# Fills of the attention passes' fronts split between DVE and POOL, and one bias load moved

## What was changed

In `load_all` the zeros are filled by POOL instead of DVE, in the same block as the loads. This helper is also used by the scan pass. In the window passes the ones (PSUM, PR, rows of XN, OT and XN2, `one`) go from a block of their own behind the loads into the block of the loads, on DVE; `eps` goes there too. What must follow the zeros stays in the second block: the two columns of VB and the rows of PICK. The first bias of the MLP gets its own buffer `hrow`, so that it is loaded with the other weights; `brow` shrinks from 384 to 288 columns, and the block that loaded the bias later is gone.

```diff
 def load_all(nc, name, pairs, zeros=(), ones=(), values=()):
...
+            @block.gpsimd
+            def _(pool):
+                for t in zeros:
+                    pool.memset(t, 0.0)
+
             @block.vector
             def _(dve):
-                for t in zeros:
-                    dve.memset(t, 0.0)
                 for t in ones:
                     dve.memset(t, 1.0)
                 for t, v in values:
...
-        rawq = sb("rawq", [C, 3 * C]); brow = sb("brow", [128, HID])
+        rawq = sb("rawq", [C, 3 * C]); brow = sb("brow", [128, 3 * C])
...
-            raw1 = sb("raw1", [C, HID]); W1 = sb("W1", [128, HID]); W2 = sb("W2", [128, HB, C + 1])
+            raw1 = sb("raw1", [C, HID]); hrow = sb("hrow", [128, HID]); W1 = sb("W1", [128, HID]); W2 = sb("W2", [128, HB, C + 1])
...
-        pad_ones = [PS[:], PR[:], XN[C:C + 1], OT[C:C + 1], VB[0:TOK, :, :, :, 2 * HD], VB[HALF:SPAN, :, :, :, 2 * HD + 1]]
-        if mlp:
-            pad_ones += [XN2[C:C + 1], one[:]]
+        ones = [PS[:], PR[:], XN[C:C + 1], OT[C:C + 1]] + ([XN2[C:C + 1], one[:]] if mlp else [])
+        sum_columns = [VB[0:TOK, :, :, :, 2 * HD], VB[HALF:SPAN, :, :, :, 2 * HD + 1]]
...
-            loads += [(raw1[:], p["fc1_w"]), (fc2row[:, 0:C], row(p["fc2_b"])), ...]
+            loads += [(raw1[:], p["fc1_w"]), (hrow[C:C + 1, :], row(p["fc1_b"])), (fc2row[:, 0:C], row(p["fc2_b"])), ...]
...
-        load_all(nc, kind, loads, zeros=zeros, values=[(J[:], 1.0 / C), (PICK[:], 0.0)] if mlp else [])
+        load_all(nc, kind, loads, zeros=zeros, ones=ones, values=[(J[:], 1.0 / C), (PICK[:], 0.0), (eps[:], EPS)] if mlp else [])
         with nc.Block() as block:
             @block.vector
             def _(dve):
-                for t in pad_ones:
+                for t in sum_columns:
                     dve.memset(t, 1.0)
                 if mlp:
-
-                    dve.memset(eps[:], EPS)
                     for g in range(C // NORM_ROWS):
                         dve.memset(PICK[NORM_ROWS * g:NORM_ROWS * g + 1], 1.0)
...
-            load_all(nc, kind + "c", [(brow[C:C + 1, 0:HID], row(p["fc1_b"]))])
             centre_outputs(nc, kind + "_fc2_out", [W2[:, j] for j in range(HB)], fc2row[:], fc2b[:], one[:], PS[:, 3, :])
-            fold_affine(nc, kind + "_fc1", raw1[:], brow[C:C + 1, :], gb[:, 2:3], gb[:, 3:4], PS[:, 2, :], [(W1[0:C + 1, :], lambda t: t)])
+            fold_affine(nc, kind + "_fc1", raw1[:], hrow[C:C + 1, :], gb[:, 2:3], gb[:, 3:4], PS[:, 2, :], [(W1[0:C + 1, :], lambda t: t)])
```

More of the change, by code:

```diff
@@ L788, in window_pass @@
             loads += [(gb[:, i:i + 1], column(p[n])) for i, n in enumerate(("g1", "b1", "g2", "b2"))]
-            loads += [(raw1[:], p["fc1_w"]), (fc2row[:, 0:C], row(p["fc2_b"])), (W2[:, :, 0:C], p["fc2_w"].rearrange("(j h) n -> h j n", j=HB))]
+            loads += [(raw1[:], p["fc1_w"]), (hrow[C:C + 1, :], row(p["fc1_b"])), (fc2row[:, 0:C], row(p["fc2_b"])), (W2[:, :, 0:C], p["fc2_w"].rearrange("(j h) n -> h j n", j=HB))]
         if kind == "L1":
```

## The program it belongs to

```python
xn = layernorm(x, g1, b1); shift by 3, cut into 7x7 windows
q, k, v = split(xn @ w_qkv + b_qkv)            # 6 heads of 16
p = softmax(q @ k.T * scale)
x = x + unshift((p @ v) @ w_proj + b_proj)
h2 = layernorm(x, g2, b2)
x = x + gelu(h2 @ w_fc1 + b_fc1) @ w_fc2 + b_fc2   # w_fc1 is 96x384, b_fc1 has 384 values
```

## Where the time went without the edit

| | |
|---|---|
| median of 3 runs | 11228.43 us (11223.51 to 11228.84) |
| profiled execution, own time | 11222.26 us |
| its span | 11220.5 us |
| mean granted TensorE clock | 0.977 |
| PE busy | 10679.5 us, 95% |
| DVE, ACT, POOL busy | 7580.4 (68%), 7550.8 (67%), 5850.2 us (52%) |
| a POOL COPY of 96x392, mean | 593 ns |
| first DVE fill of the fronts of L1, L2, L3 | at 1767.1, 5659.0, 7766.1 us |

### One profiled run, no edit

How to read it: one execution, slowest core, us unless ns; L and a number is a source line. 1 busy time by engine, 2 the same in 40 slices (tenths; PEclk the granted TensorE clock), 3 DMA queues, 4 the chain that set the end, 5 groups by cost and what they waited for, 6 DMA issues and landing times. The chain is left out here.

```text
span 11220.5 us, 391982 instructions
## 1 busy us (share of the span) xinstructions
PE 10679.5 (95%) x158292; PEld 8402.3 (75%) x158292; DVE 7580.4 (68%) x13453; ACT 7550.8 (67%) x12917; POOL 5850.2 (52%) x7492
## 2 busy tenths in 40 slices
PE   6999998999999999998989999998999999999999
PEld 3666666777777777777767777776888888888887
DVE  4555555777777777774467676766777777777776
ACT  4555554777777777774357676765777777777777
POOL 2333333777777777771034444443555555555555
PEclk9999998999999999999989999998999999999999
DMA  2111111222222222225633333332111111111110
GB/s 61 51 46 49 48 43 34 52 52 52 52 52 52 52 52 52 52 53 163 216 88 79 76 80 77 79 77 55 26 26 26 26 26 25 26 26 26 26 26 23
DMA packets 1105563, 617.40 MB, mean 55 GB/s; under 512 B 864635, under 2 KB 1076550, under 8 KB 1099688
## 3 DMA queue, kind: packets, MB, share of 16 engines
q1 hardware_dynamic: 1091368, 552.46, 20.7%
q10 hardware_dynamic: 12288, 38.54, 1.0%
HBM read 307.18 MB, written 282.75 MB: 53 GB/s over the span
## 5 line engine op out<-in xcount | busy, mean ns | idle before, releaser
L1508 POOL TENSOR_TENSOR L_HdL<-L_Hd,L_HdH 128x392 fp32r<-128x392 f32 x1536 | 1578.1, 1027 | 280.9 <-POOL L_HdH L1506 230.0
L1002 PE MATMUL banks<-L_ident,L_PR 113*113 113x113 f32 x9216 | 1204.9, 267 | 1.5 <-ACT L_PR L1247 0.8
L1002 PEld LDWEIGHTS banks<-L_ident,L_PR 113*113 113x113 f32 x9216 | 1146.0, 181 | 66.0 <-DVE L_X L1412 9.7
L1231 ACT COPY L_PT<-banks 113x452 f32<-113x452 f32 x1792 | 886.0, 538 | 397.6 <-PE banks L1002 395.4
L1247 ACT ACTIVATE L_PR<-L_SX 113x588 f32<-113x588 f32 x1536 | 1087.9, 708 | 84.6 <-DVE L_SX L1369 10.1
L1065 PE MATMUL banks<-L_VB,L_PT 113*49 113x34 f32 x36864 | 1074.3, 213 | 2.0 <-ACT L_PT L1231 1.0
L1065 PEld LDWEIGHTS banks<-L_VB,L_PT 113*49 113x49 f32 x36864 | 1006.2, 126 | 63.5 <-issue 1.6
L1363 DVE TENSOR_REDUCE L_MX<-banks 113x12 f32<-113x588 f32 x1024 | 782.7, 764 | 360.9 <-PE banks L1048 360.9
L1497 POOL CAST L_XNH<-L_XN 97x392 fp32r<-97x392 f32 x512 | 448.3, 876 | 1098.9 <-DVE L_XN L1425 1098.9
L1506 POOL CAST L_HdH<-L_Hd 128x392 fp32r<-128x392 f32 x1536 | 784.0, 510 | 329.9 <-issue 305.3
L1556 POOL COPY L_XN<-L_XR 96x392 f32<-96x392 f32 x256 | 151.8, 593 | 1290.7 <-DMA L_XR<-L_norm 1207.1
(11 more groups left out here) (247 smaller groups left out, 28650.8 us busy)
## 6 DMA issues: line engine op xcount, KB each, us to landing
L_X<-after_L SPq DMA_DIRECT2D x768, 147.0 KB
after_L<-L_X SPq DMA_DIRECT2D x512, 147.0 KB
conv_T<-L_norm_by_phase SPq DMA_DIRECT2D x96, 512.0 KB, 3.3
L_norm_by_phase<-L_XP SPq DMA_DIRECT2D x512, 84.0 KB, 2.1
scan_XT<-in_x SPq DMA_DIRECT2D x32, 1176.0 KB, 7.1
L_norm<-L_XA SPq DMA_DIRECT2D x256, 147.0 KB, 1.9
L_conv<-conv_D ACTq DMA_DIRECT2D x96, 392.0 KB, 3.0
L_XR<-L_norm SPq DMA_DIRECT2D x256, 147.0 KB, 2.4
```

The lines of the kernel that those rows point to most:

```text
L1002: mm = pe.transpose(bank(TURN[a])[0:SPAN, (k % 4) * SPAN:(k % 4 + 1) * SPAN], PR[:, st.v if lag else st.u, 2 * k:2 * k + 2, :].rearrange(" ...
L1231: act.copy(PT[:, st.v if lag else st.u, 4 * a:4 * a + 4, :].rearrange("c k q -> c (k q)"), bank(TURN[a])[0:SPAN, 0:4 * SPAN]).then_inc(s[f ...
L1508: pool.tensor_tensor(HdL[:, u, j].bitcast(F32R), Hd[:, u, j], HdH[:, u, j], ALU.subtract).then_inc(s[f"hd_parts_{j}"], 1)
```

## Expected

The longest engine of each barrier-joined block was taken to bound the fronts, TensorE at 95% busy the loops. Savings of 10.4 (L1), 9.8 (L3) and 4.4 us (L2) sum to 24.6, giving 11204 us, range 11197 to 11213.

## On the chip

The edit hardly moved the run time (-0.26%).

The changed kernel took 11193.45 us (median of 8, 11189.95 to 11201.38). The kernel before, now with 8 runs, took 11223.95 us (11215.46 to 11228.84). The ratio is 0.9974, with a 95% interval of 0.9964 to 0.9984.

A forecast was written before the change was run, and what follows sets the result against it.

The forecast's parts named there:

- 10.4 us to L1: Front of L1: moving the ones and dropping the bias load's block together save 10.4 us; the added load hides beside DVE.
- 9.8 to L3: Front of L3: the same change saves 9.8 us, as it has two loads less to hide behind.
- 4.4 to L2: Front of L2: second block starts near 5668.5 us, bias loads issue near 5669.1, saving 4.4 us.
- moving the ones out of their own block: Front of L1: 9.5 us of fills go into the load block, which ends 1.05 us later, paying 8.5 us.
- The removed block of the bias load: Front of L1: the 2.90 us gap ahead of the next reduction shrinks to about 0.95, paying 1.95 us.
- DVE would become the longest engine in the block of the loads: Front of L1: DVE's fills end near 1776.8 us, so the next block starts near 1777.8, not 1776.75.
- The scan pass gave nothing: Scan pass: no gain was expected, because its loads outlast its fills.
- POOL's fill of L2's zeros: Front of L2: at most 3494 columns of zeros take POOL some 5.3 us, less than DVE's ones.
- the loops behind them stay as they are: Loops behind the fronts: bound by TensorE at 95% busy, they do not change.
- The way to end slower that the forecast named: Loops: moved tiles or code lower the mean clock to 0.974, adding some 33 us, to 11237 us; slower given chance 0.02.

## Review

### Why the forecast of the fronts held and the time lay below its range

**Main cause.** The kernel became faster because three fronts (the small blocks of loads, fills and weight folding ahead of each attention loop, joined by barriers) got shorter, by 24.8 us together in the first pair of traces: L1's from 37.13 to 27.05 us, L2's from 42.01 to 37.64, L3's from 36.86 to 26.49. Within it, the fills of ones under the weight loads carry most. With everything changed except that the ones stayed in a block behind the loads, the fronts came to 111.5 us instead of 91.2, and the kernel stood within noise of the one before (11211.02 against 11213.93 us). So the ones are worth 20 us, and POOL's zeros and the moved bias load without them 4.5. With everything changed except that DVE filled the zeros as well, the fronts came to 99.9 us and the kernel took 11201.79, beside the same 11213.93: freeing DVE of the zeros is worth 8.7 of those us, as DVE is then what ends the block. In L2 the two parts pay only together: 41.82 us with POOL's zeros alone, 41.80 with the ones moved alone, 37.64 with both.

**The terms of the sum.** The forecast gave 10.4 us to L1, 9.8 to L3 and 4.4 to L2, 24.6 in all. The traces show 10.1, 10.4 and 4.4. That the sums lie 0.2 us apart is partly luck, as L1 paid 0.3 less than forecast and L3 0.6 more. In L1 moving the ones out of their own block was to pay 8.5 us and paid 8.3. The removed block of the bias load was to pay 1.95 us, and the wait ahead of the next reduction fell from 2.90 to 0.88 us, by 2.0. It was also said that DVE would become the longest engine in the block of the loads. It did: the next block starts 0.74 us after DVE's last fill there. The scan pass gave nothing, as forecast: its own load block is ended by loads in both kernels (DVE waits 7.75 us before and 11.07 after at its end), and its first matmul stands at 49.16 us before and at 49.27 after.

**A term that was oversized and did not matter.** POOL's fill of L2's zeros was put at 5.3 us from the cost of its copies. It took 3.2 us (1.46, 0.35 and 1.41), beside 8.5 us of DVE. POOL did not slow DVE: DVE's fill of PSUM, the one that ran beside POOL's fills, has a row of 3.47 us in both kernels. The Trainium skill, page "SBUF — State Buffer", section "Who interferes with whom", says that a VectorE instruction with at most one SBUF input, outside the two-port modes, does not contend with GpSimd. The trace agrees for this pair; no fill of SBUF by DVE ran beside one of POOL here.

**The step that failed.** The forecast was 11204 us with a range of 11197 to 11213, and the kernel took 11193.45. The step was "the loops behind them stay as they are": the forecast put nothing for everything outside the fronts and took its sum off one number for the kernel before. Two parts make up the 10.4 us between 11203.8 and 11193.45. First, the sum was taken off 11228.43 us, the median of three runs. Five more runs moved that median to 11223.95, which is 4.5 us. Second, the medians differ by 30.5 us where the fronts give 24.8 and the forecast 24.6, which is 5.9 us. The time outside the fronts does not hold still: in three executions of the unchanged kernel before it was 11104.5, 11100.3 and 11108.3 us. Single runs of it lay between 11215.5 and 11228.8 us. A lower edge only 7 us below the centre was too tight for that. The way to end slower that the forecast named, a mean granted clock of 0.974 instead of 0.977, did not come: it was 0.979 in the profiled execution.

**What stays open.** The 5 to 7 us beyond the fronts came up in three separate comparisons of the changed kernel with the one before (ratios 0.9974, 0.9974 and 0.9972, where 24.8 us alone would be 0.9978). Each interval holds 0.9978, so no single one contradicts the fronts. The new addresses do not show as their cause: with all tiles of the loops back at their old places the kernel took 11194.19 us, and the changed one beside it 11192.71. In an earlier set, though, the kernel with the old places stood only 24.9 us below the kernel before, no more than its fronts. The start of L1's loop was 5.7 us longer in the first trace of before, where the granted clock stayed at 0.50 (1.2 GHz) some 16 us longer. But a later trace of the kernel before had the short start (67.9 us) and a later one of the changed kernel the long start (73.5 us), so it is no gain of the changed program in every run; how often each program has which start, ten traces do not tell. No pass is shorter by that amount in every trace with the shortened fronts; L1 from its first load of X to the conv pass took 3326.9 to 3330.1 us before and 3323.1 to 3327.8 with them. Outside the fronts, the five traces with the shortened fronts average 11100.5 us and the three of before 11104.4, with a spread of 8 to 11 us in each group. Part of that scatter goes with the granted clock (the scan pass, below). Whether the changed program gains there or chance does is not settled.

### What to carry to other kernels

Where blocks are joined by barriers, list for each block which engine or load ends it. Work moved into a block that another engine or the loads end is free until it becomes the longest there, and what remains to be paid is the difference, not zero. Moving work between two engines pays only in a block that one of them ends: here POOL's zeros were worth nothing clear of scatter in L2's front with the ones elsewhere, and 4.2 us with the ones in the same block. For a change of a few tenths of a per cent, forecast a difference, and let the range of the time hold the scatter of single executions of the unchanged kernel on top of it.

### What the runs showed of the hardware

- The granted clock at the start of a loop rises at a moment that differs between executions of the same program. Read in slices of 3 us, it stayed at 0.50 (1.2 GHz) in L1 for 31 to 34 us after the first load of X in five of ten traces and for 47 to 48 us in the other five. In the other two attention passes it always rose after 20 to 24 us (L2) and 31 to 34 us (L3). The start of L1's loop took 67.7 to 68.7 us with the early rise and 73.4 to 73.7 with the late one. The Trainium skill, page "TensorE: Matmul & The Clock Gate", section "What's actually happening", says that the warm-up is "run-variable", as the monitor's window is free-running. The traces agree that it varies between executions, and show nothing of the cause. The section puts the variation at about 500 ns either way; here the two rises lie some 15 us apart, and the measurement decides.
- A fill by POOL costs about what one by DVE costs: 113x1632 took 1.46 us on POOL and 1.42 on DVE, 97x3136 took 2.71 and 2.67.
- A long DVE fill takes more time than its row, and what is missing stands ahead of the row. With the zeros back on DVE, the fill before that of PSUM ends at 5656.47 us (5655.11 and 1.36) and the row of 128x4096 starts at 5657.33, with DVE waiting for nothing that the profile shows. In the scan pass of the kernel before, the next small fill starts right at that row's end (34.30 and 3.47, next at 37.77). From the end of the fill before to its own end the fill of PSUM took 4.33 us, 1.06 ns per column, where the row alone gives 0.85. The Trainium skill, page "PSUM — Partial Sum Buffer", section "Specifications (TRN2)", gives 1.04 ns for it "timed from the profile rows around it". The trace agrees with that within 2%.
- The scan pass, unchanged in its loops, took between 1728.3 and 1737.5 us in ten traces, 9 us of scatter, and its length goes with the granted clock. From 70 to 170 us the mean clock was 0.88 in the shortest (1728.3 us), 0.85 in two (1730.8 and 1731.7), and 0.74 to 0.80 in the other seven (1735.2 to 1737.5). From 170 to 1760 us it reads 1.00 in all ten. Busy times by window (us, then PE, PEld, DVE, ACT, POOL busy with counts, PEclk, DMA share, GB/s), the kernel before in its first trace, then the changed kernel in its third, which gets through more matmuls there (272 against 245):

```profile
70.00:170.00 100.00, 79.53 (x245) 40.90 (x246) 40.58 (x60) 49.33 (x68) 29.92 (x25) 0.76 0.16 42
70.00:170.00 100.00, 76.79 (x272) 43.74 (x273) 44.63 (x73) 53.38 (x73) 31.36 (x26) 0.88 0.17 44
```
